# Row scales on GpSimd, a fused centring step and six chunks in the tail of a graph and expert kernel

## The edit

The chunks become TAIL = [3, 5, 6, 6, 3, 2]. DVE no longer computes the row scales. After bn_aggr it signals `moments` and goes on with one scalar_tensor_tensor for each block, (z - mean) * gamma, in place in Z. POOL computes the scales in six small instructions (`row_scales`): add eps, power -0.5, and one Newton step, each waiting for the one ahead. ACT multiplies the centred block by the row scale into Y for the first five chunks. POOL issues the accumulating transfers of chunk q-1 after the row scales of chunk q. For the last chunk (two blocks) DVE itself computes z*scale + x1, and SP writes it to the output by a plain transfer. A constant tile of -0.5 is set up by POOL at the start, and the early x1 loads cover 8 blocks in place of 10, the late ones 17 in place of 15.

```diff
-TAIL = [4, 6, 6, 6, 3]
+TAIL = [3, 5, 6, 6, 3, 2]
...
+        mhalf = sb("mhalf", [P, 8])
...
-            sp.wait_ge(out_stored, NT * 2 * DMA)
+            bs = slice(TAIL_AT[NT - 1], NB)
+            sp.wait_ge(out_ready, 1)
+            for ps in HALVES:
+                sp.dma_start(out_b[ps, bs, :], Y[ps, bs, :]).then_inc(last_stored, DMA)
+            sp.wait_ge(last_stored, 2 * DMA)
+            sp.wait_ge(out_stored, (NT - 1) * 2 * DMA)
...
+            g.memset(mhalf[:, :], -0.5).then_inc(consts_made, 1)
...
-            for q in range(NT):
+            def row_scales(q):
+
+                s, n = q % 2, TAIL[q]
+                y, t0, t1 = rstd3[s][:, 0:n], tmp3[0][:, 0:n], tmp3[1][:, 0:n]
+                link, _ = counted_link(pool, scale_steps, 5 * q)
+                pool.wait_ge(moments, q + 1)
+                if q >= 2:
+                    pool.wait_ge(normed, q - 1)
+                link(g.tensor_scalar(t0, mv3[s][:, 0:n, 1], EPS, None, ALU.add))
+                link(g.tensor_tensor(y, t0, mhalf[0:BT, 0:n], ALU.pow))
+                link(g.tensor_tensor(t1, y, y, ALU.mult))
+                link(g.tensor_tensor(t1, t1, t0, ALU.mult))
+                link(g.tensor_scalar(t1, t1, -0.5, 1.5, ALU.mult, ALU.add))
+                g.tensor_tensor(y, y, t1, ALU.mult).then_inc(scales_made, 1)
+
+            def add_out(q):
                 bs = slice(TAIL_AT[q], TAIL_AT[q + 1])
-                pool.wait_ge(out_ready, q + 1)
+                pool.wait_ge(normed, q + 1)
                 pool.wait_ge(xb_loaded[q], 2 * DMA)
                 for ps in HALVES:
                     g.dma_start(out_b[ps, bs, :], Y[ps, bs, :], accum_op=ALU.add).then_inc(out_stored, DMA)
+
+            for q in range(NT):
+                row_scales(q)
+                if q >= 1:
+                    add_out(q - 1)
...
-            for q in range(NT):
-                act.wait_ge(stats_made, q + 1)
+            for q in range(NT - 1):
+                act.wait_ge(scales_made, q + 1)
+                act.wait_ge(centred, q + 1)
                 for b in range(TAIL_AT[q], TAIL_AT[q + 1]):
                     c = b - TAIL_AT[q]
-                    ins = a.activation(Y[0:BT, b, :], Z[0:BT, b, 0, :], ACT.Identity,
-                                       bias=nmr3[q % 2][:, c:c + 1], scale=rstd3[q % 2][:, c:c + 1])
+                    ins = a.activation(Y[0:BT, b, :], Z[0:BT, b, 0, :], ACT.Copy, scale=rstd3[q % 2][:, c:c + 1])
                 ins.then_inc(normed, 1)
...
-            def finish(q):
-                bs = slice(TAIL_AT[q], TAIL_AT[q + 1])
-                y = Y[0:BT, bs, :]
-                dve.wait_ge(normed, q + 1)
-                v.tensor_tensor(y, y, gamma_b[:, :].unsqueeze(1).to_broadcast([BT, TAIL[q], D]), ALU.mult).then_inc(out_ready, 1)
-
...
+                if q >= 2:
+                    dve.wait_ge(scales_made, q - 1)
                 for c in range(n):
                     ins = v.bn_aggr(mv3[s][:, c, :], stats3[0:BT, c, :])
-                link(ins)
-                rsqrt(v, link, mv3[s][:, 0:n, 1], [w[:, 0:n] for w in tmp3], rstd3[s][:, 0:n])
-                v.scalar_tensor_tensor(nmr3[s][:, 0:n], mv3[s][:, 0:n, 0], -1.0, rstd3[s][:, 0:n], ALU.mult, ALU.mult).then_inc(stats_made, 1)
-                if q >= 1:
-                    finish(q - 1)
-            finish(NT - 1)
+                ins.then_inc(moments, 1)
+                dve.wait_ge(moments, q + 1)
+                for c in range(n):
+                    ins = v.scalar_tensor_tensor(z[:, c, 0, :], z[:, c, 0, :], mv3[s][:, c, 0:1], gamma_b, ALU.subtract, ALU.mult)
+                ins.then_inc(centred, 1)
+            dve.wait_ge(scales_made, NT)
+            dve.wait_ge(centred, NT)
+            for c in range(n):
+                ins = v.scalar_tensor_tensor(Y[0:BT, b0 + c, :], z[:, c, 0, :], rstd3[s][:, c:c + 1], xb(b0, NB)[:, c, :], ALU.mult, ALU.add)
+            ins.then_inc(out_ready, 1)
```

More of the change, by code:

```diff
@@ L254, in build @@
         rstd3 = [part(TM)[0:BT, :] for _ in range(2)]
-        nmr3 = [part(TM)[0:BT, :] for _ in range(2)]
         tmp3 = [part(TM)[0:BT, :] for _ in range(2)]
@@ L387, in build @@
         summed = sem("summed")
-        stats_made = sem("stats_made")
+        moments = sem("moments")
+        scale_steps = sem("scale_steps")
+        scales_made = sem("scales_made")
+        centred = sem("centred")
         normed = sem("normed")
@@ L391, in build @@
         out_stored = sem("out_stored")
+        last_stored = sem("last_stored")
         out_b = out.rearrange("(b p) d -> p b d", p=BT)
@@ L557, in _ @@
             g.memset(need[0:1, 0:1], 0.0).then_inc(consts_made, 1)
-            pool.wait_ge(consts_made, 8)
+            pool.wait_ge(consts_made, 9)
             g.affine_select(out=ident[:, :], in_=ident[:, :], compare_op=ALU.not_equal, fill=1.0,
@@ L564, in _ @@
             g.tensor_copy(iota16[:, :], iota_f).then_inc(consts_made, 1)
-            pool.wait_ge(consts_made, 11)
+            pool.wait_ge(consts_made, 12)
             g.tensor_copy(ident16[:, :], ident[:, :]).then_inc(consts_made, 1)
@@ L814, in _ @@
             t = nc.tensor
-            pe.wait_ge(consts_made, 13)
+            pe.wait_ge(consts_made, 14)
             pe.wait_ge(rows_ready, 3)
@@ L1036, in edge_flags @@
             def edge_flags():
-                dve.wait_ge(consts_made, 13)
+                dve.wait_ge(consts_made, 14)
                 dve.wait_ge(edge_out, 3)
```

## The computation

```
h   = layernorm(x)
x1  = x + h @ W_self + mean over incoming edges(h[src]) @ W_neigh + b
xt  = layernorm(x1)
moe = for each row: the two best of 16 experts, softmax weights,
      relu(xt @ w1[e] + b1[e]) @ w2[e] + b2[e], summed with the weights
y   = xt + moe
out = x1 + (y - mean(y)) / sqrt(var(y) + 1e-5) * gamma + beta
```

## Where the time went without the edit

| | before |
|---|---|
| median of 3 runs | 930.67 us |
| the profiled execution | 929.28 us |
| its span, first to last instruction | 927.0 us |
| around the span | 2.28 us |
| DVE busy | 551.1 us (59%) |
| POOL busy | 605.4 us (65%) |
| PE busy | 539.6 us (58%) |

### Profiler output for the unedited kernel

How to read it: one execution, slowest core, us unless ns; L and a number is a source line. 1 busy time by engine, 2 the same in 40 slices (tenths; PEclk the granted TensorE clock), 3 DMA queues, 4 the chain that set the end, 5 groups by cost and what they waited for, 6 DMA issues and landing times.

```text
span 927.0 us, 15136 instructions
## 1 busy us (share of the span) xinstructions
PE 539.6 (58%) x4348; PEld 434.4 (47%) x4348; DVE 551.1 (59%) x1472; ACT 296.6 (32%) x699; POOL 605.4 (65%) x590
## 2 busy tenths in 40 slices
PE   0023456555565556656555566533699999999610
PEld 0012334434343444434444344323589999998400
DVE  8813355566655566564554554478467777775494
ACT  2701121111212112100010000010289989997522
POOL 2067777777777777777777777406757777776012
PEclk9995577676657666676666666755899999999855
DMA  7444555655655555544444444310142222224986
GB/s 185 137 130 146 156 161 167 182 177 176 189 174 175 171 164 169 150 127 125 129 122 126 124 125 129 94 51 0 53 106 93 87 92 88 77 79 105 205 152 83
DMA packets 64943, 120.09 MB, mean 130 GB/s; under 512 B 11567, under 2 KB 39391, under 8 KB 64892
## 3 DMA queue, kind: packets, MB, share of 16 engines
q0 software_dynamic: 29472, 72.56, 27.8%
q1 hardware_dynamic: 35272, 46.48, 17.6%
q10 hardware_dynamic: 148, 0.43, 0.2%
HBM read 100.21 MB, written 21.19 MB: 131 GB/s over the span
## 4 chain that ended last, share of the span: by engine, by line
POOL 45%; PE 21%; issue 15%; DVE 10%; DMA 6%; ACT 1%; POOLq 0%; ACTq 0%; SPq 0%; DVEq 0%
POOL arena L592 43%; PE PS L956 9%; PE PS L968 8%; DMA arena<-h_tab,arena 2%; PE PS L944 1%; DMA arena<-xh_tab,tok_of 1%; PE PS L933 1%; DVE arena L1374 1%; DVE W L1075 1%; DVE W L1370 1%; DVE W L1365 1%; DMA W<-z_tab 1%; DMA W<-in_dst 1%; DVE W L1358 1%; POOL AGG L608 1%
## 5 line engine op out<-in xcount | busy, mean ns | idle before, releaser
L592 POOL DMA_INDIRECT arena<-h_tab,arena x416 | 417.2, 1003 | 161.0 <-issue 159.5
L836 PE MATMUL PS<-arena 128*128 128x257 f16 x416 | 143.5, 360 | 236.0 <-DMA arena<-h_tab,arena 235.9
L836 PEld LDWEIGHTS PS<-arena 128*128 128x128 f16 x416 | 51.4, 124 | 274.3 <-issue 190.7
L837 PE MATMUL PS<-arena 128*128 128x256 f16 x416 | 146.3, 366 | 0.0
L1107 DVE TENSOR_TENSOR arena<-iota,arena 128x512 f16<-128x512 f16 x104 | 70.3, 692 | 50.8 <-PE PS L837 41.6
L1148 DVE TENSOR_TENSOR AGG<-AGG,PS 128x384 f32 x52 | 28.9, 555 | 118.5 <-PE PS L843 111.4
L956 PE MATMUL PS<-arena,AGG 128*128 128x128 f16 x1536 | 97.4, 220 | 1.8 <-DVE AGG L1324 1.8
L968 PE MATMUL PS<-AGG,arena 128*128 128x256 f16 x768 | 95.6, 273 | 0.2 <-DVE arena L1335 0.2
L707 ACT ACTIVATE arena<-PS 128x257 f32<-128x257 f32 x52 | 19.8, 380 | 231.7 <-PE PS L837 231.7
L697 ACT ACTIVATE arena<-arena 125x256 f16<-125x256 f32 x25 | 10.4, 417 | 255.4 <-DVE arena L1177 255.4
L626 POOL DMA_INDIRECT z_tab<-arena,meta_of x64 | 71.2, 1112 | 31.5 <-issue 17.9
(11 more groups left out here) (197 smaller groups left out, 995.4 us busy)
## 6 DMA issues: line engine op xcount, KB each, us to landing
W<-in_L_ffn_w SPq DMA_DIRECT2D x31, 512.0 KB, 4.1
arena<-h_tab,arena POOLq DMA_INDIRECT x416
W<-z_tab SPq DMA_DIRECT2D x3, 1344.0 KB
arena<-h_tab SPq DMA_DIRECT2D x25, 125.0 KB
arena<-in_x SPq DMA_DIRECT2D x25, 125.0 KB
out<-arena SPq DMA_DIRECT2D x25, 125.0 KB
xh_tab<-arena SPq DMA_DIRECT2D x25, 125.0 KB
out<-W POOLq DMA_DIRECT2D x3, 672.0 KB, 6.9
```

Of the source, the lines that this page charges most:

```text
L592: g.indirect_dma_start(msg[:, s, u, 0:2 * D], None, h_tab[:, :], bass.IndirectOffsetOnAxis(ap=srcT[:, t:t + 1], axis=0)).then_inc(gathered ...
L836: t.matmul(p, oh[:, h, u, :], msg[:, s, u, D:2 * D + 1], start=first, stop=False)
L837: return t.matmul(p[:, 0:D], oh[:, h, u, :], msg[:, s, u, 0:D], start=False, stop=last)
```

## Forecast, written ahead of the run

DVE was taken to bound the tail until 915.6 us, then about 11.4 us of storing. Summing DVE's and POOL's schedules and the stores put the end at 920.0, 7.0 below 927.0; time 923.7, said as 923, range 915 to 932.

## Timing with the edit

Faster: a run takes 0.74% less time than it did.

The changed kernel takes 922.22 us (median of 7 runs, 919.83 to 926.51); the kernel before takes 928.03 beside it (7 runs, 927.43 to 931.82). The ratio of the mean times (922.35 to 929.26 us) is 0.9926, with a 95% interval of 0.9900 to 0.9952: faster by 0.74%, 6.9 us.

A forecast was written before the change was run, and what follows sets the result against it.

The forecast's parts named there:

- The bound before: Tail of the kernel before: DVE bounds it from 869.07 to 915.6 us, then about 11.4 us of storing.
- the scales off DVE: DVE in the tail: five row-scale chains of 2.5 us leave it, -12.5 us.
- The centring: DVE in the tail: 25 new centring instructions at 0.345 us (ends 0.28 and 0.43), 8.6 us in all.
- POOL's steps: Row scales on POOL: six steps at 0.4 us, 2.4 us an undisturbed chain; the power 0.5 us.
- The two engines meet: Tail: POOL and DVE take turns, each meeting delaying DVE some 0.15 us, 0.7 to 1.0 a chunk; POOL's chain becomes 3.0.
- POOL late at the end: End of the tail: POOL, not DVE, is late, as chunk 3's stores stand ahead of the last scales.
- Z and the late x1 loads: Tail's start: late x1 loads cost 0.5 us (ends 0 and 1); Z loads covered to 0.3 us.
- the other price: Stores at the end: by the skill page a 672 KB store lands in 3.6 us, not 6.9; end about 4 us sooner.
- the prediction's own signs of being wrong: A power over 1.5 us, DVE waiting for Z mid-tail, or the stretch ahead of 862 us moving over 1 us.
- Rival 1: Tail: the steps don't meet and POOL's steps are cheap, 0.2 us; time 917; chance 0.20.
- Rival 2: Tail: POOL's steps wait for whole additions, chain about 5 us, DVE delayed 2 a chunk; 926 to 930; chance 0.19.
- Rival 3: POOL's power is slow and holds DVE; each us above 0.5 costs 6x at the end, up to 936; chance 0.14.

The follow-up runs named there:

- no-scales kernel: Changed kernel with POOL's six row-scale instructions a chunk replaced by one memset to 1.0; tail 53.5 us against 56.9, span 916.9, one run.
- split addition: Changed kernel with DVE's addition of the two expert rows cut into one instruction a block; tail 58.0 us against 56.9, span 922.7, one run.
- three chunks direct: Changed kernel with the last three chunks finished by DVE (scale and x1) and stored by SP; 916.95 us, ratio to before 0.9839, tail 52.6.
- second Newton step: Changed kernel with the Newton step run twice on POOL, four more instructions a chunk; tail 60.2 us against 56.9, span 923.9, one run.
- five chunks: Changed kernel with the old chunks [4, 6, 6, 6, 3], all through ACT and POOL's accumulating stores; 924.66 us, ratio to before 0.9942, tail 58.8.

## Looking back

### Why the prediction was right, point by point

*The bound before, and the scales off DVE: right.* Without the moved scales the times show no gain (1.0002); with them and the fused centring alone there are 6.2 of the 8.0 us of the tail.

*The centring: forecast too small.* 0.345 us a block was forecast, from the statistics, 8.6 us for 25 blocks; it took 10.4, 1.8 more, and a chunk of six takes 2.46 us, 0.41 a block. The upper end, 0.43, covers it.

*POOL's steps: the forecast had the small ones too dear and the power too cheap.* A product undisturbed takes 0.20 us and the next begins 0.08 later, 0.28 in place of 0.4. The power takes 0.72 us for two elements a partition, 1.42 for six, in place of 0.5: about 0.18 us for each element more. The undisturbed chain of the last chunk is 912.49 - 910.35 = 2.1 us (2.4 forecast).

*The two engines meet: wrong.* The step that failed is "Each POOL step that meets one delays DVE by some 0.15 us". DVE loses nothing, 0 in place of the forecast 4.4 us (the no-scales kernel), and its chunk of six lasts 8.7 us where 9.5 was forecast. The turns of the earlier trace rows were between long operations; here only POOL waits, and up to 2.0 us. So the chain of chunk 3, 3.0 us in the forecast, took 4.2 (898.03 to 902.20).

*POOL late at the end: right, but sooner than forecast.* In the forecast POOL had stored chunk 2 by 902.9 and waited for DVE's moments of chunk 4 (904.2). In the run the moments were there at 903.85 and POOL was busy with the stores of chunk 2 until 904.91, so it was already behind. The stores of chunk 3 were forecast 907.2 - 862.54 = 44.7 us after the Z issue and went out at 43.6; the end from there was forecast at 12.8 us and took 13.4. The terms of opposite sign nearly cancelled: DVE 2.5 us earlier at its last moments (37.4 us from its first addition where 39.9 was forecast), POOL's chains longer. The tail came out at 56.9 where the sum said 57.5. That the total hit within 1 us is in part this cancelling, which is luck. The 672 KB stores landed in 7.0 us, as the row of the kernel before said (6.9); the "about 4 us sooner" that the prediction gives for the other price doesn't come out of its own schedule, in which the stores of chunk 4 are issued only at 911.9: it would be nearer 3.

*Z and the late x1 loads: right.* DVE waited 0.57 us for chunk 1 (0.3 forecast) and not again. From the last scatter's issue to the first Z issue it took 4.28 us in place of 4.06, and 3.8 to 4.7 in the experiments; 0.5 more was forecast. One of the prediction's own signs of being wrong did come: the stretch ahead of the tail moved by 2.3 us, over the 1 us that it allowed. Of this, 1.8 us are there at the last gather, where the executions differ anyway, so nothing points to a cost that was overlooked; that the change costs nothing there isn't shown either.

*The rivals.* Rival 1 was right that DVE isn't delayed, and wrong in its reason: the steps do meet, and POOL waits; its cheap steps hold for the small ones alone. Rival 2's waits for a whole addition did occur, without its delay of DVE. Rival 3 was right that the power is dear, 1.42 us for six elements, 0.9 above the forecast; but DVE does not stop for it, so the factor 6 did not apply.

The Trainium skill ("SBUF — State Buffer", the section on who interferes with whom) says that a DVE instruction with two SBUF inputs contends with a GpSimd instruction that reads SBUF, because its second input comes through a read interface that both share. This case's traces agree on POOL's side: beside a plain addition a step of 0.20 us took up to 2.01. On DVE's side they show nothing: both kinds of instruction have two SBUF inputs, and the addition takes 1753 ns beside POOL's steps and 1752 without, the centring 479 and 480. Here the measurement decides.

What stays open: when POOL gets in. The kind of DVE instruction, the distance at which they follow each other (0.40 us or 0.34), the number of elements and the moment at which the step begins all changed together, and two rows go against the first of these (chunk 0 of the split addition, the 1.80 us of three chunks direct). Open too is why the power has hardly any waiting beside the centring: for three elements it took 0.96 us there and 0.89 with no two-input work of DVE beside it (second Newton step, five chunks).

### What to carry to other kernels

Here a serial chain of small instructions on the busiest engine was worth moving to an idle one although its steps are dearer there; but then the idle engine has a queue, and what stands in it behind the chain (here the stores) sets the end. After such a move, read which engine the last part of the chain of waits runs through, and shorten that queue: taking two more chunks' stores out of POOL's shortened the tail by another 4.3 us (the ratios, 0.9926 and 0.9839, say 8, with some 4 of uncertainty). Where two engines meet in a memory, look in the trace at both sides of the meeting before putting a price on it, for the price can fall on one of them alone.

### What the runs showed of the hardware that had not been expected

- A GpSimd power of -0.5 over 125 partitions took 0.72 and 0.89 us for 2 and 3 elements a partition undisturbed, and 0.96, 1.27 and 1.42 for 3, 5 and 6 beside DVE's centring, which was not slowed by it (479 ns against 480).
- Four GpSimd steps of 0.20 us that met one plain DVE addition of two SBUF operands took 1.2 to 2.0 us in the changed kernel and ended with the addition, which was not slowed (1753 ns against 1752); a fifth, begun 0.06 us ahead of an addition, took 0.24. Cut in up to six additions, the run held the step for 1.3 to 2.4 us three times and let three steps through at 0.25 to 0.28 in another chunk. Beside scalar_tensor_tensor with a pointer scalar a step took 0.25 to 0.55, with one exception of 1.80.
- From the issue of chunk 3's accumulating stores to the end it took 12.0 us in the kernel before and with five chunks, where chunk 4's follow at once and nothing else is stored. In the kernels where SP stores only the last chunk, 256 KB, it took 12.5 to 14.3 (13.4 in the changed one), so it is no fixed length.
